# A column of ones in the second normalised rows, two chunks per PSUM bank, other places for a tile's steps, a reordered front, first gathers outside the branch

## The edit

The second normalised rows `xn` get a constant 1 in their last column, so that the token product sums the softmax weights there too and the logits get their bias from a last row of `wxs`; `wfx` is loaded and folded in the main pass. The separate addition of the logit bias and the running sum of softmax weights are gone, and so are the product of that sum with ones and the bias products of the token stage. Two chunks share a PSUM bank, with one signal from TensorE for both. A tile's steps have other numbers. In the front there are four x buffers instead of three, two buffers of edge lists, three list loads per turn instead of four, the last rows of the weights are spread by a product instead of a broadcast load, and loads and steps have another order. The gathers of the first tile are issued before GpSimd reads the flag.

```diff
+PAIRS = -(-CPT // 2)
+assert PAIRS % BANKS == 0 and 2 * KW <= 512
...
-    XR = 3
+    XR = 4
...
-    raw = sb(scope, "p_raw", [MC, 4, 2, P], I32)
-    rows = sb(scope, "p_rows", [MC, 2, 4, 2, P])
+    raw = sb(scope, "p_raw", [MC, 2, 3, 2, P], I32)
+    rows = sb(scope, "p_rows", [MC, 2, 3, 2, P])
...
-    w_last = sb(scope, "p_w_last", [P, R, D])
+    w_last = sb(scope, "p_w_last", [1, R, D])
...
-                if e:
-                    sp.wait_ge(rows_ok, e)
-                for n, (a, shift) in enumerate(((dst, 0), (typ, 0), (src, 0), (dst, 1))):
-                    sp.dma_start(raw[:, n, :, :], edges(a, e, shift)).then_inc(raw_in, 16)
+                if e >= 2:
+                    sp.wait_ge(rows_ok, e - 1)
+                for n, a in enumerate((dst, typ, src)):
+                    sp.dma_start(raw[:, e % 2, n, :, :], edges(a, e)).then_inc(raw_in[e % 2], 16)
...
             load_edges(0)
             load_x(1)
+            load_edges(1)
             for h in range(DH):
                 sp.dma_start(slw[:, h, :], sl_w[h * P:(h + 1) * P, :]).then_inc(sl_in, 16)
             load_x(2)
+            load_x(3)
             for i in range(TURNS):
-                if i + 1 < EDGE_TURNS:
-                    load_edges(i + 1)
+                store_table(i)
                 if i + XR < TURNS:
                     load_x(i + XR)
-                store_table(i)
+                if i + 2 < EDGE_TURNS:
+                    load_edges(i + 2)
                 if i == 1:
...
+                    sp.dma_start(w_last[:, :, :], w_rel[:, D - 1:D, :].rearrange("r a n -> a r n")).then_inc(last_in, 16)
...
-                if i in (4, 5):
-                    h = i - 4
+                if i in (5, 6):
+                    h = i - 5
                     sp.dma_start(w_sb[:, h, :, 0:D], w_rel[:, h * P:(h + 1) * P, :].rearrange("r p n -> p r n")).then_inc(rel_in, 16)
-                if i == 6:
-                    sp.dma_start(w_last[:, :, :], w_rel[:, D - 1:D, :].rearrange("r a n -> a r n").to_broadcast((P, R, D))).then_inc(rel_in, 16)
...
-                if j == 2 * DH:
+                if j == 2 * DH + 1:
+                    dve.wait_ge(wx_ok, j)
+                    nc.vector.tensor_tensor(wxs[:, :, :], wxs[:, :, :], p_fold[:, 1:2, :].to_broadcast((P, DH, HG)), ALU.subtract).then_inc(wx_ok, 1)
+                    dve.wait_ge(wx_ok, j + 1)
+                    nc.vector.scalar_tensor_tensor(out=wxs[:, DH - 1, :], in0=bfull[:, :], scalar=ident[:, P - 1:P], in1=wxs[:, DH - 1, :],
+                                                   op0=ALU.mult, op1=ALU.add).then_inc(wx_ok, 1)
+                elif j == 2 * DH:
...
+            def last_rows(n):
+                dve.wait_ge(last_ps, n + 1)
+                if n == 0:
+                    dve.wait_ge(rel_in, 16 * DH)
+                    dve.wait_ge(ones_col, 2)
+                for h in range(DH):
+                    w = w_sb[:, h, n * R // 2:(n + 1) * R // 2, 0:D]
+                    nc.vector.tensor_tensor(w, w, p_fold[:, :, :].rearrange("p a (b d) -> p (a b) d", d=D), ALU.subtract).then_inc(rel_ok, 1)
+            for a in range(CLEARED, CLEARED + 4):
+                clear(a)
...
-                if FOLD_AT <= i < FOLD_AT + DH:
-                    h = i - FOLD_AT
-                    if h == 0:
-                        dve.wait_ge(rel_in, 16 * (DH + 1))
-                        dve.wait_ge(ones_col, 2)
-                    nc.vector.tensor_tensor(w_sb[:, h, :, 0:D], w_sb[:, h, :, 0:D], w_last[:, :, :], ALU.subtract).then_inc(rel_ok, 1)
...
+            for a in range(CLEARED):
+                clear(a)
             for i in range(TURNS):
+                deviation(i)
...
+                if 0 < i <= EDGE_TURNS:
+                    columns(i - 1)
+                if i == 1:
+                    nc.scalar.activation(idx[:, 0:EARLY, :], p_cols[:, 0, 0:EARLY * CPT].rearrange("p (k c) -> p k c", c=CPT),
+                                         ACT.Copy).then_inc(cols_ok, 1)
+                if CLEARED + 4 <= i + CLEARED - 4 < PLANES:
+                    clear(i + CLEARED - 4)
...
+            pe.wait_ge(last_in, 16)
+            for n in range(2):
+                if n:
+                    pe.wait_ge(rel_ok, DH)
+                for a in range(2):
+                    r = n * R // 2 + 2 * a
+                    e = nc.tensor.matmul(p_fold[:, a, :], ones[0:1, :], w_last[0:1, r:r + 2, :].rearrange("p r d -> p (r d)"), start=True, stop=True)
+                e.then_inc(last_ps, 1)
...
-    S_HT, S_HTC, S_OWN, S_OWNADD = 10 - CPT, 11 - CPT, 13 - CPT, 14 - CPT
-    S_DEG, S_XS, S_STATS, S_AGGR, S_STD, S_XN = 14, 15, 16, 17, 18, 22
-    S_XT, S_XTC, S_LG, S_ADD, S_MIN, S_EXP = 23, 24, 26, 28, 29, 30
-    S_INV, S_REAL, S_SW, S_SUM, S_TOK, S_SWT, S_SWTC, S_OUT = 35, 36, 37, 39, 43, 47, 48, 50
+    S_HT, S_HTC, S_OWN, S_OWNADD = 10 - CPT, 11 - CPT, 15 - CPT, 16 - CPT
+    S_DEG, S_XS, S_STATS, S_AGGR, S_STD, S_XN = 14, 15, 16, 17, 18, 20
+    S_XT, S_XTC, S_LG, S_MIN, S_EXP = 24, 25, 27, 29, 30
+    S_INV, S_REAL, S_SW, S_SWT, S_SWTC, S_TOK = 35, 36, 37, 41, 42, 47
...
-            return last_lg, least[:, 1, :], last_ex, tot[:, 1, :]
-        return lg[:, :], least[:, 0, :], ex[:, :], tot[:, 0, :]
+            return p_acc[:, :], least[:, 1, :], last_ex, tot[:, 1, :]
+        return p_lg[:, :], least[:, 0, :], ex[:, :], tot[:, 0, :]
...
-            nc.vector.tensor_scalar(xn[:, k, :], sx[:, k, HG:ROW], mv[:, 0:1], dev[:, 1:2], ALU.subtract, ALU.mult).then_inc(xn_ok, 1)
-        if n == S_ADD:
-            if ends(t, general) and t == TILES - 1:
-                dve.wait_ge(summed, CHUNKS)
-            else:
+            nc.vector.tensor_scalar(xn[:, k, 0:D - 1], sx[:, k, HG:ROW - 1], mv[:, 0:1], dev[:, 1:2], ALU.subtract, ALU.mult).then_inc(xn_ok, 1)
+        if n == S_MIN:
+            from_lg, to_least, _, _ = softmax_in(t, general)
+            if not (ends(t, general) and t == TILES - 1):
                 behind(dve, ex_ok, t)
...
-            nc.vector.tensor_tensor(softmax_in(t, general)[0], p_lg[:, :], bfull[:, :], ALU.add).then_inc(lg_ok, 1)
-        if n == S_MIN:
-            dve.wait_ge(lg_ok, t + 1)
-            from_lg, to_least, _, _ = softmax_in(t, general)
             nc.vector.tensor_reduce(to_least, heads(from_lg), AX_X, ALU.min).then_inc(least_ok, 1)
...
-        if n == S_SUM:
-            dve.wait_ge(sum_ok, t + 1)
-            dve.wait_ge(sw_ok, t + 1)
-            nc.vector.tensor_tensor(sw_sum[:, :], sw_sum[:, :], sw[:, :], ALU.add).then_inc(sum_ok, 1)
...
-                    behind(pe, lg_ok, t)
+                    if not (ends(t, general) and t == TILES - 1):
+                        behind(pe, ex_ok, t)
                     if ends(t, general):
-                        pe.wait_ge(swT_ok, min(t - 1, TILES - 4))
+                        pe.wait_ge(swT_ok, TILES - 4)
                     else:
-                        behind(pe, swT_ok, t if general else t - 1)
+                        behind(pe, swT_ok, t)
+                    if ends(t, general) and t == TILES - 1:
+                        pe.wait_ge(xs_ok, TILES)
                     pe.wait_ge(xT_ok, t + 1)
...
+    def fold_fx(dve):
+        dve.wait_ge(fx_in, 16 * (DH + 2))
+        nc.vector.tensor_tensor(wfx[:, :, :], wfx[:, :, :], sx[:, 5:6, 0:HG].to_broadcast((P, DH, HG)), ALU.subtract).then_inc(fx_ok, 1)
+        dve.wait_ge(fx_ok, 1)
+        nc.vector.scalar_tensor_tensor(out=wfx[:, DH - 1, :], in0=sx[:, 6, 0:HG], scalar=ident[:, P - 1:P], in1=wfx[:, DH - 1, :],
+                                       op0=ALU.mult, op1=ALU.add).then_inc(fx_ok, 1)
+        dve.wait_ge(fx_ok, 2)
...
                                     pattern=[[0, 1]], channel_multiplier=-1).then_inc(real_ok, 1)
+            for c in range(CPT):
+                pool.indirect_dma_start(
+                    out=rows[:, c, :], out_offset=None, in_=table,
+                    in_offset=bass.IndirectOffsetOnAxis(ap=idx[:, 0, c:c + 1], axis=0),
+                ).then_inc(gathered[c], 16)
             general = pool.value_load(flag[0:1, 0:1], min_val=0, max_val=1)
...
-                            if not (first and k == 0):
-                                pool.wait_ge(summed, (p - 1) * CPT + c + 1)
-                                pool.sem_inc(passed, 1)
+                            if first and k == 0:
+                                continue
+                            pool.wait_ge(summed, (p - 1) * PAIRS + c // 2 + 1)
+                            pool.sem_inc(passed, 1)
...
+            nc.vector.memset(xn[:, :, D - 1:D], 1.0).then_inc(xn_ones, 1)
...
+                    if c % 2 == 0:
+                        dve.wait_ge(summed, p * PAIRS + c // 2 + 1)
                     a = acc[:, :, bass.ds(at, LOC)]
-                    nc.vector.tensor_tensor(a, a, p_chunk[:, c % BANKS, 0:KW].rearrange("p (a l) -> p a l", l=LOC), ALU.add).then_inc(added, 1)
```

(87 more changed lines are left out.)

134 lines of the change are left out of this document (63 added, 71 removed).

## What the kernel has to compute

```python
h = _layernorm(x)                                   # 12500 x 256, float32
hW = jnp.einsum('nd,rde->rne', h, weight)           # 8 relations
m = segment_sum(hW[edge_type, src], dst)            # 212500 edges, sorted by dst
x = x + h @ sl_w.T + sl_b + m / jnp.maximum(degree, 1.0)[:, None]

z = _layernorm(x)
fx_mid = (z @ W_fx + b_fx)                          # 8 heads of 64
x_mid = (z @ W_x + b_x)
slice_weights = softmax((x_mid @ W_slice + b_slice) / clip(temperature, 0.1, 5.0))
slice_norm = slice_weights.sum(axis=2)              # over the nodes
slice_token = einsum('bhnc,bhng->bhgc', fx_mid, slice_weights) / (slice_norm + 1e-05)
q, k, v = slice_token @ W_q, slice_token @ W_k, slice_token @ W_v
out_slice = softmax(q @ k.T * 64 ** -0.5) @ v
x = x + einsum('bhgc,bhng->bhnc', out_slice, slice_weights) @ W_out + b_out
```

## The kernel as it stood

| what | value |
|---|---|
| median of 3 runs | 2514.15 us |
| lowest, highest | 2510.88, 2521.73 us |
| the profiled execution, its own time | 2525.44 us |
| its span | 2523.4 us |
| mean granted TensorE clock | 0.982 |
| TensorE matmuls busy | 2283.7 us (90%) |
| VectorE busy | 1335.0 us (53%) |
| ScalarE busy | 696.4 us (28%) |
| GpSimd busy | 1684.3 us (67%) |

### One profiled run, no edit

The page is one execution under the profiler, slowest core; times in us unless marked ns, Lnnn a source line. Parts: engine busy times, 40 slices in busy tenths (PEclk is TensorE's granted clock), DMA queues, the critical chain, the costliest instruction groups (busy, mean ns, idle before and its releaser), DMA issues. The chain is left out here.

```text
span 2523.4 us, 50477 instructions
## 1 busy us (share of the span) xinstructions
PE 2283.7 (90%) x13306; PEld 1973.6 (78%) x13306; DVE 1335.0 (53%) x3689; ACT 696.4 (28%) x2400; POOL 1684.3 (67%) x1797
## 2 busy tenths in 40 slices
PE   1369999999999999999999999999999999998999
PEld 0258888888878888888788878888888888886888
DVE  5635555555555555555555556555555555552222
ACT  5602222223323323233233323333233233221000
POOL 0067777777777777777777777777777777750550
PEclk9999999999999999999999999999999999998899
DMA  8843444444444444444444444444444444443792
GB/s 255 256 120 114 126 133 136 134 135 137 136 136 135 131 132 136 138 136 137 135 137 135 136 138 136 137 137 135 126 135 137 137 137 136 136 107 131 279 375 76
DMA packets 169181, 372.18 MB, mean 147 GB/s; under 512 B 38098, under 2 KB 86363, under 8 KB 168861
## 3 DMA queue, kind: packets, MB, share of 16 engines
q0 software_dynamic: 79968, 218.47, 30.4%
q1 hardware_dynamic: 74781, 137.09, 16.0%
q10 hardware_dynamic: 14112, 12.85, 1.5%
HBM read 304.04 MB, written 64.23 MB: 146 GB/s over the span
## 5 line engine op out<-in xcount | busy, mean ns | idle before, releaser
L1114 POOL DMA_INDIRECT a_rows<-table,a_idx x1666 | 1609.1, 966 | 511.3 <-issue 366.3
L1287 PE MATMUL ap_chunk<-a_spot,a_rows 128*128 128x96 f32 x6664 | 928.4, 278 | 136.4 <-DVE acc L1210 66.6
L1287 PEld LDWEIGHTS ap_chunk<-a_spot,a_rows 128*128 128x128 f32 x6664 | 879.0, 195 | 210.4 <-DVE acc L1210 82.4
L1210 DVE TENSOR_TENSOR acc<-acc,ap_chunk 128x192 f32 x1666 | 586.5, 352 | 769.6 <-PE ap_chunk L1287 703.2
L1302 PE MATMUL ap_acc<-w_sb,acc 128*128 128x257 f32 x3136 | 777.0, 391 | 0.4 <-DVE s_sx L714 0.4
L1302 PEld LDWEIGHTS ap_acc<-w_sb,acc 128*128 128x128 f32 x3136 | 579.1, 195 | 71.0 <-issue 0.6
L786 ACT ACTIVATE s_ex<-s_lg,s_least 128x64 f32<-128x64 f32 x776 | 258.8, 335 | 155.7 <-DVE s_least L740 155.7
L777 ACT ACTIVATE s_hT<-sp_x 128x256 f32<-128x256 f32 x98 | 37.6, 384 | 712.9 <-PE sp_x L818 712.9
L1190 DVE TENSOR_TENSOR a_spot<-a_count,keys 128x384 f32<-128x384 f32 (+1 forms) x392 | 225.8, 577 | 1.1 <-issue 1.1
L849 PEld LDWEIGHTS sp_tok<-s_xn,s_sw 128*128 128x128 f32 x784 | 149.6, 191 | 64.3 <-issue 45.4
L849 PE MATMUL sp_tok<-s_xn,s_sw 128*128 128x256 f32 x784 | 187.0, 382 | 2.9 <-DVE s_sw L755 2.9
(11 more groups left out here) (167 smaller groups left out, 1272.0 us busy)
## 6 DMA issues: line engine op xcount, KB each, us to landing
mid<-s_sx SPq DMA_DIRECT2D x98, 384.0 KB, 2.9
o_sl<-mid SPq DMA_DIRECT2D x98, 384.0 KB, 14.2
a_rows<-table,a_idx POOLq DMA_INDIRECT x1666
p_x<-in_x SPq DMA_DIRECT2D x14, 896.0 KB
table<-p_hn SPq DMA_DIRECT2D x14, 896.0 KB, 8.5
s_bs<-in_x SPq DMA_DIRECT2D x98, 128.0 KB, 3.0
s_hrow<-table SPq DMA_DIRECT2D x98, 128.0 KB, 3.9
out<-o_ot ACTq DMA_DIRECT2D x98, 128.0 KB, 5.4
```

Source lines behind the costliest of these rows:

```text
L1114: pool.indirect_dma_start(out=rows[:, c, :], out_offset=None, in_=table, in_offset=bass.IndirectOffsetOnAxis(ap=idx[:, k, c:c + 1], axis=0 ...
L1210: nc.vector.tensor_tensor(a, a, p_chunk[:, c % BANKS, 0:KW].rearrange("p (a l) -> p a l", l=LOC), ALU.add).then_inc(added, 1)
L1287: e = nc.tensor.matmul(p_chunk[:, c % BANKS, h * KEYS:(h + 1) * KEYS], rows[:, c, h * P:(h + 1) * P], spot[:, c, :], start=True, stop=True)
```

## A guess before measuring

The prediction took GpSimd's gathers to bound the main pass, unchanged at about 2110 us. Savings of 11 (front), 2 (flag) and 7 us (end) sum to 20 us: 2514 - 20 = 2494 us, range 2482 to 2507 us.

## Timing with the edit

The edit hardly moved the run time (-0.21%).

The kernel after takes 2511.45 us (median of 20 runs, 2506.75 to 2517.40), the kernel before 2516.79 us (20 runs, 2510.12 to 2523.31). The ratio is 0.9979 with a 95% interval of 0.9969 to 0.9989: faster by 5.3 us, where 20 were forecast.

What follows compares the result with a forecast made beforehand.

Steps and rivals of the forecast that it cites:

- GpSimd paces the main pass, its gathers 1.25 to 1.27 us apart, and neither TensorE nor VectorE does: Main pass: GpSimd's gathers set the pace at 1.27 us each, 21.5 us a tile, with TensorE busy 20.5 us.
- Nothing holds GpSimd up, so the pass stays at about 2110 us: Main pass: GpSimd's longest wait for a product is 0.3 us, so 1666 gathers still take about 2110 us.
- The additions and sums taken from VectorE save nothing: Main pass: removing two VectorE operations of 0.69 us a tile, with the wider ring of banks, saves nothing.
- The front gives 11 us: Before the main pass: more x buffers, earlier lists and about 2 MB less traffic return 11 of 30 us waited.
- Gathers ahead of the flag give 2 us: Start of the pass: the first gather, 4.11 us after GpSimd's last mask, starts earlier; counted as 2 us.
- The end gives 7 us: After the pass: no token-sum copy, bias addition (0.7 us) or token-stage bias products and copies (some 3.5 us) saves 7 us.
- The strongest way to the slow side: moved steps make TensorE wait: Main pass: TensorE, 1.1 us a tile spare, waits 1.5 us a tile, costing 39 us and ending at 2533 us.

## Review

### Why the prediction was wrong

The main cause of the outcome: VectorE operations with two SBUF inputs hold a gather that starts while they run, and the change moved more of them onto such starts. Of 1666 gathers 148 took over 1.0 us before and 208 after, and together they took 33.5 and 49.4 us longer than the usual 0.945 us each; the pass from first to last gather grew from 2115.4 to 2131.4 us. With a reduction of one SBUF input in place of each build of the 0/1 matrix (same place, same duration; the graph layer's sums are left out of the result), the changed kernel took 2478.9 us, 0.984 of the kernel before, where it took 0.998 with its builds, and the kernel before took 0.994 of its time. Builds so cost 1.4% after and 0.6% before.

- *GpSimd paces the main pass, its gathers 1.25 to 1.27 us apart, and neither TensorE nor VectorE does.* Right: the pauses between gathers sum to 507.2 us in both kernels.
- *Nothing holds GpSimd up, so the pass stays at about 2110 us.* This step failed: the pass grew by 16.0 us. It was read from the waits, which show only time between gathers. The holding lies inside a gather's own duration: the mean of 963 ns stood 18 ns above the 945 ns of most gathers, 30 us in 1666.
- *The additions and sums taken from VectorE save nothing.* Wrong in both directions. The running sum, two SBUF inputs, held gathers for 10.0 us, and that came back. But builds went from 16.7 to 34.4 us and the products of exponentials and reciprocals from 5.5 to 14.0 us. With one chunk per bank the changed kernel's held time was 45.3 us, with old step places 30.6 us, with both 17.9 us: new places and pairs share in it, the places seemingly more. The two kernels with old places also had 21.6 and 38.9 us of new pauses between gathers, which shift the gathers by themselves, so how much is due to which is not settled.
- *The front gives 11 us.* It gave 5.5 in this pair of profiles, and 4 to 7.5 us by the first gathers of all eight. The wait for edge lists fell only from 24.0 to 16.1 us, VectorE now waits 7.0 us for the relation weights, and ahead of the last turn it waits 5.0 us in order for the bias product. Which of these keeps the 11 us away was not tried.
- *Gathers ahead of the flag give 2 us.* They gave 3.7: the first gather stands 0.37 instead of 4.11 us behind the mask, and no pause opens between gathers. Alone, in the kernel before, this took 5.5 us off (0.9978, interval 0.9959 to 0.9998).
- *The end gives 7 us.* The end, from the last gather on, fell from 270.9 to 249.6 us; two other profiles with the old token stage had 263.0 and 267.2 us, so 13 to 21 us. The operations named were there, but the clock was left out. In the three profiles with the old stage TensorE's granted clock averaged 0.65, 0.85 and 0.80 between 2306 and 2340 us, with stretches at the lower level, 1.2 GHz; in the changed kernel it was 1.00. From the copy of the turned tokens (`t_tokT`) to the first output addition the instructions are the same in both; with the old stage they took 32.5, 24.8 and 25.4 us, and in each of the five profiles with the new stage 20.1 to 20.2 us, at a granted clock of 1.00. That the removed products (128 x 1 and 1 x 64 weights, between which TensorE also paused) are why the clock fell was not tried alone.
- *The strongest way to the slow side: moved steps make TensorE wait.* It did not happen in the change, but waits came with the old places put back into the changed kernel: between 1000 and 2100 us TensorE waited 57.6 us for the normalised rows, the pauses between gathers grew by 21.6 us over the pass, and the gain was gone (1.0014).

The sum in the profiles: 9.2 us ahead of the pass and 21.3 behind it, less 16.0 in it. That is 14.5 us, as the profiled execution of the kernel before was a long one. With the ends of the two other profiles it is 6.6 and 10.8 us; timed were 5.3 (by its interval, 2.8 to 7.8), which the first meets and the second does not. A gain of about the forecast's size was there (5.3 + 16.0 = 21.3 us); the pass took most of it back.

### What to carry to other kernels

When GpSimd's gathers pace a kernel, look at the spread of their durations, not only at the waits between them: 945 ns for most and up to 1480 for some meant here that something held them. Take VectorE work with two SBUF inputs out of that stretch, or give it one SBUF input (another from PSUM, or a reduction), before moving steps about; one SBUF input alone is not always enough, as the normalised rows, a subtraction and product with two scalars, held gathers too; less VectorE work is not a gain by itself, as its place against the gathers' starts changes with every reordering. And what a change does to TensorE's granted clock in a short serial stage can be worth more than its removed instructions: here 4.6 to 12.4 us behind the copy of the turned tokens.

### What the runs showed of the hardware that was not expected

- A gather is open to being held only near its start: what counts is an operation that began before it and still runs some 0.12 us behind it. Every build, product and running sum that began at least 0.035 us before a gather and ran over 0.125 us behind its start (164 before, 223 after) held the gather, for the rest of the operation less 0.12 us, to within 0.015 us; those that held it for less than 0.055 us are the ones that the 1.0 us leaves out. None of the 49 builds before and 34 after that began with the gather or behind its start, and ran 0.14 us behind that start, held it. The price was 0.24 us in the mean (49.4 us by 208), and at most 0.53 us. The Trainium skill, page SBUF — State Buffer, section SBUF: two separate sides, has the loser of the lock wait for the whole instruction; the gather of 1228.58 us, held 0.28 us by a product that ended at 1229.00, agrees.
- The effect is regular enough to forecast: 33.5 us held and 507.2 us of pauses in one profile of before, 32.3 and 507.3 in another kernel with the same main pass; for the changed kernel with reductions in place of its builds 2477 us were forecast and 2478.9 measured.
- GpSimd's queue reads a flag and branches while gathers run: with the first seventeen gathers ahead of the flag, the 4.11 us in front of the first gather became 0.37, and no pause between gathers was longer than 0.31 us.
